# Layer 0 of a two-layer sequence model: recurrence on two h buffers, norms issued between the gates, half of the squares on GpSimd

### What is the reference?

```
x = x + L0_attn(layernorm(x))     # the recurrence, below
x = x + L0_ffn(layernorm(x))      # 1024 -> 4096 -> 1024, weights fake-quantised by max|W|, plus LoRA, gelu
x = x + L1_attn(layernorm(x))     # token shift, k/v/r products, wkv scan, output product
x = x + L1_ffn(layernorm(x))      # three 1024 x 1024 products, tanh

# L0_attn, on xn = layernorm(x):
k = xn @ Wz + bz
log_coeffs = -softplus(k)
log_values = -softplus(-k) + log_g(xn @ Wh + bh)
h = exp(a_star + cumlogsumexp(log_values - a_star)),  a_star = cumsum(log_coeffs)   # h_t = c_t h_{t-1} + (1-c_t) g_t
out = layernorm(h) * gamma + beta + xn

# fake_quant_weight(W):
scale = max(abs(W)) / 127
Wq = clip(round(W / scale), -128, 127) * scale
```

### Which lines change?

- h of even and odd tiles goes to two buffers. The second lies where the second weight of the product chain and the staging buffers of the maxima were, so these move: the maxima now go by chunks of 0.5 MB through four buffers (two by two given up as LN1 of tiles 2 and 3 needs their place; in tile 3 two other buffers of 0.5 MB are used).
- Gates of one tile and norms of the tile before are issued in one order, group by group (`step`). The gate products of group m+1 are issued ahead of the VectorE part of group m. After tile 3 a fifth round of steps does the norms of tile 3, between the first feed-forward products of tiles 0 and 1.
- The norms of h and x1 read mean and inverse deviation from PSUM (two pairs of banks are set apart, four banks go round); scale and bias of h's norm move from ScalarE into VectorE operations. The bias of X is added on ScalarE after the feed-forward product that follows.
- In the statistics of h and x1 every second square is made on GpSimd, and in those of LN1 all squares are on ScalarE (tile 0 as before). SQC and SQQ have three buffers.
- LN1 of tile 0 is on VectorE. The casting loads of Wz and Wh are in halves; the loads of A1, A2 and W1 are issued behind LN1 of tile 0, and the loads for the maxima behind Wh. The products of the three matrices move from tiles 0 and 1 to tiles 1 and 2.

```diff
-    A2b = at("A2B", oWB + 16 * KB, [P, KT, D], BF16)
+    A2b = at("A2B", oX + 32 * KB, [P, KT, D], BF16)
...
-    STA = [at("STA%d" % i, oXB + (16 + 8 * i) * KB, [P, 2 * D], F32) for i in range(2)]
-    STB = [at("STB%d" % i, oWB + (16 + 8 * i) * KB, [P, 2 * D], F32) for i in range(2)]
+    STX = [at("STX%d" % i, oXB + (16 + 4 * i) * KB, [P, D], F32) for i in range(4)]
...
-    PRW = [at("PRW%d" % i, o + 16 * KB, [P, KT, D], BF16) for i, o in ((0, oWB), (1, oWA))]
+    PRW = [at("PRW%d" % i, o + 16 * KB, [P, KT, D], BF16) for i, o in ((0, oWA), (1, oWB))]
...
-    H = at("H", oHB, [P, KT, N], F32)
+    H = [at("H%d" % i, o, [P, KT, N], F32) for i, o in ((0, oHB), (1, oWB + 16 * KB))]
...
+    SQC = [at("SQC%d" % i, o, [P, N], BF16) for i, o in enumerate((oSQ, oSQ + 2 * KB, oROW + 6 * KB))]
+    SQQ = [at("SQQ%d" % i, o + KB, [P, N], BF16) for i, o in enumerate((oSQ, oSQ + 2 * KB, oROW + 6 * KB))]
+    SQT = at("SQT", oROW + 4 * KB, [P, N], F32)
...
+    pb.add(0, 1, 2, 3)
+    pairs = ((4, 5), (6, 7))
+    pair_free = [(), ()]
...
-    wz_tok = cast_load("wz", WZb[:], WZ)
-    wh_tok = cast_load("wh", WHb[:], WH)
-    a1_tok = cast_load("a1", A1b[:], A1T)
-    a2_tok = cast_load("a2", A2b[:], A2I)
-    w1_tok = cast_load("w1", W1b[:], W1T)
-    x_in[1, 0] = load("x10", X[1][:, 0:4, :], XT[:, 1, 0:4, :])
+    wz_tok = []
+    wh_tok = []
+    for h in range(2):
+        hs = slice(h * N, (h + 1) * N)
+        wz_tok.append(cast_load("wz%d" % h, WZb[:, :, hs], WZ[:, :, hs]))
+        wh_tok.append(cast_load("wh%d" % h, WHb[:, :, hs], WH[:, :, hs]))
+    x_in[1, 0] = load("x10", X[1][:, 0:4, :], XT[:, 1, 0:4, :], wz_tok[0])
     x_in[1, 1] = load("x11", X[1][:, 4:8, :], XT[:, 1, 4:8, :])
...
+    def rows_pa(st):
+
+        act_set(LNEXP)
+        S.need(st.tok, sqt_free[0])
+        b = S.done(se.activation(SQT[:], pb.ap(st.bs), AF.Square))
+        V.need(b)
+        st.var = V.done(ve.tensor_sub(pb.ap(st.bq), pb.ap(st.bq), SQT[:]))
+        sqt_free[0] = st.var
+
+    def rows_pb(st):
+        act_set(LNEXP)
+        S.need(st.var)
+        c = S.done(se.activation(pb.ap(st.bq), pb.ap(st.bq), AF.Ln, bias=SM[:, 120:121]))
+        S.need(c)
+        return S.done(se.activation(pb.ap(st.bq), pb.ap(st.bq), AF.Exp, scale=-0.5))
+
...
-    def p1_chunk(hbm, c, col):
-        i = p1["i"]
-        p1["i"] += 1
-        early = i < 6
-        s = (STA if early else STB)[i % 2]
-        name = ("sta%d" if early else "stb%d") % (i % 2)
-        if i in (6, 7):
-            sta_free[i % 2] = p1["wb"]
-        q, k2 = c // 4, (c % 4) * 2
-        tok = load(name, s[:].rearrange("p (a d) -> p a d", a=2),
-                   hbm[q, k2:k2 + 2].rearrange("a p d -> p a d"), sta_free[i % 2])
-        V.need(tok, const_tok)
-        r = V.done(ve.tensor_reduce(MX[:, col + c:col + c + 1], s[:], AX.X, OP.max,
-                                    apply_absolute_value=True))
-        sta_free[i % 2] = r
-        p1_last[i] = r
+    p1_off = set()
+    chunks = [(w, q, k8) for w in range(2) for q in range(4) for k8 in range(8)]
...
+    def p1_load():
+        while p1_bufs and p1_next[0] < len(chunks):
+            name, ap_, tok = p1_bufs.pop(0)
+            w, q, k8 = chunks[p1_next[0]]
+            d = load(name, ap_, (WFC, WPR)[w][q, k8], tok)
+            p1_wait.append((p1_next[0], name, ap_, d))
+            p1_next[0] += 1
+
...
+    def p1_reduce():
+        if not p1_wait:
+            return
+        c, name, ap_, d = p1_wait.pop(0)
+        V.need(d, const_tok)
+        col = c % 32
+        r = V.done(ve.tensor_reduce(MX[:, col:col + 1], ap_, AX.X, OP.max, apply_absolute_value=True))
+        p1_last[name] = r
+        if name not in p1_off:
+            p1_bufs.append((name, ap_, r))
+            p1_load()
+        if c == 31:
+            fin_fc()
+        if c == 63:
+            fin_pr()
+
+    def p1_retire(*names):
+
+        p1_off.update(names)
+        while any(w[1] in p1_off for w in p1_wait):
+            p1_reduce()
+        p1_bufs[:] = [b for b in p1_bufs if b[0] not in p1_off]
 
 
...
-    def ln1_stats(t):
-        st = Stats(0)
-        for kk in range(KT):
-            stat_one(st, kk, X[t][:, kk, :], x_in[t, kk // 4], sq=("S" if kk % 2 else "G"))
-        return rows(st)
-
     tmp_free = [None]
...
-                G.need(*[p1_last[i] for i in range(6) if i in p1_last])
+                G.need(p1_last["stx%d" % (2 * t - 4)], p1_last["stx%d" % (2 * t - 3)])
             b = G.done(ge.tensor_mul(XB[t][:, js, :], TMP[:], bc(rs[:], 2)))
             tmp_free[0] = b
             xn_tok[t, j] = b
-            G.need(b)
+        row_free[0] = (b,)
+        for j in range(4):
+            js = slice(2 * j, 2 * j + 2)
+            G.need(xn_tok[t, j])
             y_tok[t, j] = G.done(ge.tensor_add(X[t][:, js, :], X[t][:, js, :], XB[t][:, js, :]))
-        row_free[0] = (b,)
 
     cv_free = [None, None]
...
-    def gates(t, m):
-        Tq.need(wz_tok, wh_tok, *[xn_tok[t, j] for j in range(4)])
+    h_free = [(), ()]
...
+    car_tok = [None]
+    zh_tok = [None]
+
+    def gate_front(t, m):
         ms = slice(m * P, (m + 1) * P)
+        Tq.need(wz_tok[m // 4])
         bz = pb.take(Tq)
         for kk in range(KT):
+            Tq.need(xn_tok[t, kk // 2])
             ins = te.matmul(pb.ap(bz), WZb[:, kk, ms], XB[t][:, kk, :], start=(kk == 0), stop=(kk == KT - 1))
         tz = Tq.done(ins)
+        Tq.need(wh_tok[m // 4])
         bh = pb.take(Tq)
         for kk in range(KT):
             ins = te.matmul(pb.ap(bh), WHb[:, kk, ms], XB[t][:, kk, :], start=(kk == 0), stop=(kk == KT - 1))
...
+        front[t, m] = (bh, th, c, s)
+
+    def gate_back(t, m):
+
+        bh, th, c, s = front[t, m]
+        i = m % 2
         V.need(th, s)
         g = V.done(ve.scalar_tensor_tensor(SG[i][:], pb.ap(bh), DR[:, 8 + m:9 + m], SG[i][:], OP.add, OP.max))
         pb.give(bh, g)
         V.need(g, c)
         u = V.done(ve.scalar_tensor_tensor(SG[i][:], CG[i][:], 1.0, SG[i][:], OP.subtract, OP.mult))
-        V.need(u, *h_free[0])
+        V.need(u, car_tok[0], *h_free[t % 2])
         init = 0.0 if t == 0 else CAR[:, m:m + 1]
-        cv_free[i] = V.done(ve.tensor_tensor_scan(H[:, m, :], CG[i][:], SG[i][:], init, OP.mult, OP.subtract))
-        zh_tok[0] = th
-        return cv_free[i]
-
-    zh_tok = [None]
-
...
-    def layer0(t, sth, sc):
...
+    sub2_tok = {}
+    st1 = {}
+    sth = {}
+    st2 = {}
+    x1_tok = {}
+    HALF = (slice(0, 4), slice(4, 8))
+
...
+    def x1_stats(t, kks):
+        if t not in st2:
+            st2[t] = Stats(pair=t % 2)
+        for kk in kks:
+            stat_one(st2[t], kk, X[t][:, kk, :], x1_tok[t, kk], sq=("G" if kk % 2 else "S"))
...
+    def h_sub(t):
+        h = H[t % 2]
+        st = sth[t]
+        V.need(st.tok, car_tok[0])
+        for hs in HALF:
+            st.sub = V.done(ve.tensor_sub(h[:, hs, :], h[:, hs, :], bc(pb.ap(st.bs), 4)))
+
+    def h_scale(t, rt):
+        h = H[t % 2]
+        st = sth[t]
+        V.need(st.sub, rt)
         for m in range(KT):
-            sc[m] = gates(t, m)
-            if t < 2:
-                comp_step()
-                comp_step()
+            st.mul = V.done(ve.scalar_tensor_tensor(h[:, m, :], h[:, m, :], SM[:, 16 + m:17 + m],
+                                                    pb.ap(st.bq), OP.mult, OP.mult))
+        pair_free[t % 2] = (st.mul,)
+
+    def h_add(t):
+        h = H[t % 2]
+        V.need(sth[t].mul)
         for m in range(KT):
-            stat_one(sth, m, H[:, m, :], sc[m])
-        if t + 1 < NT:
-            rt = ln1_stats(t + 1)
-            ln1_norm(t + 1, rt)
-        layer0(t, sth, sc[KT - 1])
-    while fill_list:
-        fill(1)
-
+            V.need(y_tok[t, m // 2])
+            x1_tok[t, m] = V.done(ve.scalar_tensor_tensor(X[t][:, m, :], h[:, m, :], SM[:, 24 + m:25 + m],
+                                                          X[t][:, m, :], OP.add, OP.add))
+
+    def x1_sub(t):
+        h = H[t % 2]
+        st = st2[t]
+        V.need(st.tok, x1_tok[t, KT - 1])
+        for hs in HALF:
+            st.sub = V.done(ve.tensor_sub(h[:, hs, :], X[t][:, hs, :], bc(pb.ap(st.bs), 4)))
+        sub2_tok[t] = st.sub
+
+    def x1_scale(t, rt):
+        h = H[t % 2]
+        st = st2[t]
+        V.need(st.sub, rt)
+        for hs in HALF:
+            xh_tok[t] = V.done(ve.tensor_mul(XB[t][:, hs, :], h[:, hs, :], bc(pb.ap(st.bq), 4)))
+        pair_free[t % 2] = (xh_tok[t],)
+        h_free[t % 2] = (xh_tok[t],)
+
+    def add_b(t):
+
+        S.need(sub2_tok[t])
+        for m in range(KT):
+            e = S.done(se.activation(X[t][:, m, :], X[t][:, m, :], AF.Identity, bias=SM[:, 32 + m:33 + m]))
+        x2_tok[t] = [e] * KT
+
+
+    st = Stats(pair=1)
+    for kk in range(KT):
+        stat_one(st, kk, X[0][:, kk, :], x_in[0, kk // 4], sq=("S" if kk % 2 else "G"))
+    rows_pa(st)
+    V.need(st.tok, x_in[0, 0], x_in[0, 1])
+    for hs in HALF:
```

(245 more changed lines are left out.)

80 lines of the change are left out of this document (41 added, 39 removed).

### What does the profiler show before the change?

One profiled execution on the slowest core, in us unless ns is written; L12 is line 12 of the kernel. 1 busy time (PEld: TensorE's weight loads), 2 busy tenths in 40 slices (PEclk: granted clock), 3 DMA queues, 4 the chain that ended last, 5 costly groups with the idle time before them and its releaser, 6 DMA issues.

```text
span 1741.7 us, 14727 instructions; the slowest of 8 cores (1729.6 to 1741.7 us)
## 1 busy us (share of the span) xinstructions
PE 1107.9 (64%) x4548; PEld 441.9 (25%) x4548; DVE 928.9 (53%) x1262; ACT 558.7 (32%) x890; POOL 198.2 (11%) x112
## 2 busy tenths in 40 slices
PE   1096178065075108999999999925657755754954
PEld 0041033021021003444444444412213212221421
DVE  0132652754357555533534431287578588587763
ACT  2036245256155402121222212302421531623423
POOL 1502700802500000000000000001000110110110
PEclk7597589567576557999999999967768866877978
DMA  9910212410021264311311324210000100100101
GB/s 224 207 29 0 73 73 84 157 73 1 24 97 48 97 217 133 109 49 37 97 61 61 98 67 90 49 49 1 0 1 1 49 1 0 49 1 0 49 1 48
DMA packets 25755, 109.01 MB, mean 63 GB/s; under 512 B 2000, under 2 KB 2128, under 8 KB 23376
## 3 DMA queue, kind: packets, MB, share of 16 engines
q1 hardware_dynamic: 20656, 88.15, 14.9%
q0 software_dynamic: 5024, 19.92, 6.8%
HBM read 117.51 MB, written 10.49 MB: 73 GB/s over the span
## 4 chain that ended last, share of the span: by engine, by line
PE 42%; DVE 23%; issue 12%; ACT 11%; DMA 9%; POOL 3%; DVEq 0%; SPq 0%; ACTq 0%; POOLq 0%
PE PS L575 13%; PE PS L591 12%; DMA STA<-WFC 3%; DVE XB L643 3%; PE PS L408 3%; ACT SQC L247 3%; PE PS L761 3%; DMA STB<-WFC 2%; ACT SQQ L249 2%; PE PS L797 2%; DVE MX L295 2%; DVE ALF L726 2%; PE PS L258 2%; DMA STB<-WPR 2%; PE PS L463 2%
## 5 line engine op out<-in xcount | busy, mean ns | idle before, releaser
L258 PE MATMUL PS<-SQC,ONES 128*128 128x512 bf16 x160 | 83.6, 523 | 238.5 <-ACT SQQ L249 222.1
L575 PE MATMUL PS<-XB,FCW 128*128 128x512 bf16 x1024 | 226.3, 382 | 1.9 <-DVE PRW L346 1.9
L591 PE MATMUL PS<-HM,PRW 128*128 128x512 bf16 x1024 | 223.9, 379 | 1.1 <-DVE PRW L346 1.1
L579 ACT ACTIVATE HM<-PS,SM,QS 128x512 bf16<-128x512 f32 x128 | 99.8, 780 | 356.6 <-PE PS L575 356.6
L595 DVE SCALAR_TENSOR_TENSOR X<-PS,QS,X 128x512 f32<-128x512 f32 x128 | 93.2, 748 | 159.4 <-PE PS L591 159.3
L575 PEld LDWEIGHTS PS<-XB,FCW 128*128 128x128 bf16 x1024 | 99.9, 98 | 126.7 <-issue 9.7
L591 PEld LDWEIGHTS PS<-HM,PRW 128*128 128x128 bf16 x1024 | 99.5, 98 | 123.8 <-issue 5.4
L463 PE MATMUL PS<-XB,WZB 128*128 128x512 bf16 x256 | 71.9, 432 | 91.7 <-POOL XB L447 68.3
L687 PE MATMUL PS<-XB,WKB 128*128 128x512 bf16 x256 | 67.8, 413 | 95.7 <-DVE XB L643 95.7
L247 ACT ACTIVATE SQC<-X 128x512 bf16<-128x512 f32 x128 | 79.5, 623 | 139.7 <-DVE X L765 66.3
L761 PE MATMUL PS<-XB,WOB 128*128 128x512 bf16 x256 | 64.4, 418 | 74.6 <-POOL XB L751 74.6
(11 more groups left out here) (108 smaller groups left out, 1686.5 us busy)
## 6 DMA issues: line engine op xcount, KB each, us to landing
STG<-WFC SPq DMA_DIRECT2D x32, 512.0 KB, 3.6
STB<-WPR SPq DMA_DIRECT2D x16, 1024.0 KB, 5.7
STG<-WPR SPq DMA_DIRECT2D x32, 512.0 KB, 3.9
STB<-WFC SPq DMA_DIRECT2D x10, 1024.0 KB, 6.1
X<-XT SPq DMA_DIRECT2D x8, 1024.0 KB, 14.4
YT<-X SPq DMA_DIRECT2D x8, 1024.0 KB, 3.9
STA<-WFC SPq DMA_DIRECT2D x6, 1024.0 KB, 17.0
WZB<-WZ POOLq DMA_DIRECT2D x1, 2048.0 KB, 30.6
```

The source lines that it names most:

```text
L258: te.matmul(pb.ap(st.bs), ONES[:], SQC[i][:], start=(kk == 0), stop=(kk == KT - 1))
L575: ins = te.matmul(pb.ap(b), FCW[q % 2][:, kk, m * P:(m + 1) * P], XB[t][:, kk, :], start=(kk == 0), stop=(kk == KT - 1))
L579: e = S.done(se.activation(HM[i][:, m, :], pb.ap(b), AF.Gelu, bias=SM[:, 88 + 8 * q + m:89 + 8 * q + m], scale=QS[:, 0:1]))
L591: ins = te.matmul(pb.ap(b), PRW[q % 2][:, kk, m * P:(m + 1) * P], HM[i][:, kk, :], start=(kk == 0), stop=(kk == KT - 1))
```

### What were the times without the change?

| | before |
|---|---|
| time, median of 3 runs | 1746.6 us (1744.38 to 1754.24) |
| profiled execution, its own time | 1742.77 us |
| its span on the slowest core | 1741.7 us (cores 1729.6 to 1741.7) |
| mean granted TensorE clock of the cores | 0.795 to 0.824 |
| busy, share of the span: TensorE, VectorE, ScalarE, GpSimd | 64%, 53%, 32%, 11% |
| chain that ended last: TensorE, VectorE, no visible wait, ScalarE, DMA | 42%, 23%, 12%, 11%, 9% |

### What did the forecast say?

The prediction took order to bound layer 0, with VectorE becoming the nearest limit: 413 us at 75% busy, plus 35 and about 22, ends near 470, not 696. So 1746.6 - 226 = 1520 us, range 1455 to 1605.

### Did it help?

The kernel now needs 6.2% less time.

The changed kernel took 1634.5 and 1643.2 us, against 1745.5 us (median) before: a ratio of 0.938, 95% interval 0.931 to 0.945. The kernel is faster by about 6%, less than half of the 226 us that were forecast.

A forecast was written before the change was run, and what follows sets the result against it.

The forecast's parts named there:

- the 226 us that were forecast: Whole kernel: layer 0's end point moves from about 696 us to near 470, a gain of 226 us.
- Layer 0 is bound by order and no engine is the limit: Layer 0, 0 to 666 us: one h buffer forces gates and norms to alternate; VectorE is busy only 306 us.
- Gates may begin near 35 us: Start of layer 0: without a 17 us chunk wait and GpSimd's LN1 of tile 0, gates begin near 35, not 88.
- VectorE's work stays at about 310 us: Layer 0: VectorE takes over scale, bias and LN1 of tile 0 but loses some contention, so about 310 us.
- VectorE will be 75% busy: Layer 0: VectorE becomes the nearest limit, kept from full by in-order waits, table loads and maxima streaming; 413 us.
- 22 of norm chain at the end: End of layer 0: about 22 us of norm chain in which VectorE starves.
- layer 0 ends near 470: End of layer 0: near 470 us, with the first feed-forward products of two tiles done; before, about 696.
- Maxima streaming and table loads will cost some: Layer 0: two-buffer streaming of the maxima in tile 3 and more table loads help keep VectorE at 75% busy.
- The feed-forward block gives nothing back: Behind layer 0: the feed-forward block is bound by TensorE and gives back none of the 226 us gain.
- Strongest way to be slower: Layer 0: chained queues make five rounds over 130 us each, ending near 700, kernel 1755 us; slower given 0.03.

### Why was the prediction wrong in size and right in direction?

The kernel became about 100 us faster (1742.8 to 1643.2 us in the profiled executions), and the main cause lies at the two ends of layer 0, not in its middle.

- *The start, 50 us.* Gates start at 37.9 us and not at 88.3, since LN1 of tile 0 (the layer norm ahead of the gates) no longer waits for a weight chunk and runs on VectorE.
- *The end, 67 us.* Between the last group of gate products and the first product with the second feed-forward weight lie 99 us and not 166. Most of the maxima of the second feed-forward weight, which stood there in a row of loads and reductions, are now taken during the gates: they had 52 of the 166 us of the chain and have 13 of the 99. The other 28 us were not taken apart; the first feed-forward products are now issued between the norms of the last tile.
- *The middle, 10 us lost.* Here gates and norms were to overlap. It took in 37 us of VectorE's reductions for the maxima (66.9 us and not 29.4), and squares given to GpSimd held TensorE. With the squares back on ScalarE the middle took 405.6 us and not 456 (446 before), with the maxima thinned 426.

The start and the end are read from the two traces. The middle was tested. With only the squares of h and x1 put back on ScalarE, layer 0 ended at 546.0 us and not at 592.9, and the kernel took 1605.4 and 1609.0 us. With norms issued first and gates after, and all these squares on ScalarE, layer 0 ended at 593.3: the new order brings about what the squares on GpSimd cost. That holds against an order in which the reductions for the maxima stand in a row ahead of the gates (one wait of TensorE of 46.7 us); against another order its worth is not known.

The points of the prediction:

- *Layer 0 is bound by order and no engine is the limit.* Right. After the change VectorE is busy 331 of 593 us and still no engine is full.
- *Gates may begin near 35 us.* Right: 37.9.
- *VectorE's work stays at about 310 us.* Slightly low: 331 us were busy up to the first product with the second feed-forward weight, against 320 before up to the same point. That is not the miss.
- *VectorE will be 75% busy, so its 310 us take 413, plus 35 at the start and 22 of norm chain at the end: layer 0 ends near 470.* The 75% are the step that failed. VectorE was 56% busy, and layer 0 ended at 593 us, 123 later. Nothing in the rows supported 75%: before it had been 46% up to 666 us, and the figure left out what is queued in front of what. Taking causes away brought 96 of the 123 us. Putting the squares of h and x1 back on ScalarE brought 46.9 us alone, cutting LN1 on GpSimd short 58.6 alone, thinning the maxima to a sixteenth of the weights 39.6 alone, all three 95.9 (the first two remove the same holds). Part of this is work and not order, since VectorE's work fell from 331 to 250 us with all three. VectorE was then 50% busy, and 61% with the squares alone put back, so no kernel here came near 75%. The 27 us left are not settled. One candidate was not tried: the first squares of tile 0 wait on GpSimd behind a casting load that the change split in two, and the first statistics matmul comes at 23.1 us and not at 9.6.
- *Maxima streaming and table loads will cost some.* Right in kind: the maxima cost 40 us. Table loads in layer 0 rose from 10 to 22, of 1.28 us each, 15 us more work on ScalarE; what of it lies on the critical path was not measured.
- *The feed-forward block gives nothing back.* Nearly: it took 451 us and not 445, and the whole stretch behind layer 0 gave back 6.8 of 106.5 us. Six of the sixteen chunks of the second weight quarter were quantised before that stretch in the kernel before and none in the changed one; their 12 small matmuls took 2.8 us. The rest is not explained.
- *Strongest way to be slower: gates, squares on GpSimd and maxima loads chained one behind another.* This mechanism was at work, but only in part: TensorE stood 25.6, 27.1 and 10.2 us behind squares that waited for LN1 on GpSimd. It should have moved the central value, not only the tail. The sum given for it does not carry its 1755 us either: five rounds of 130 us after a start of 35 end at 685, earlier than the 696 of the kernel before.

The clock did not eat the gain: TensorE's granted clock up to the first product with the second feed-forward weight was 0.77, where it had been 0.69 before. It still falls behind holds: after TensorE had stood still for 25.6 us (to 99 us), eight gate products took 3.41 us, which is the level of 1.2 GHz, against 1.73 us at 2.4 GHz where TensorE had been kept busy. What these slow stretches cost was not tested by itself.

### What carries over to other kernels?

Before work is given to an idle engine, look at what that engine's queue holds ahead of it at that moment, and at what stands behind the consumer in the queue of the next engine: a 1 us square behind 30 us of other work stopped TensorE for 26 us. When overlap is forecast, don't multiply a busy time by a hoped-for share; list for each round the instruction that arrives last. And when a gain is measured, read it by stretches: here it lay at the two ends, while in the middle the new order brought about what the squares on GpSimd cost.

### What did the runs show of the hardware?

GpSimd and VectorE slowed each other, depending on where VectorE's operands lie. VectorE's timeline of the kernel with squares on ScalarE, just before LN1 starts on GpSimd (at 67.2 us) and during it:

```profile
66.17 0.69 DVE L543 SCALAR_TENSOR_TENSOR SG<-CG,SG 128x512 f32<-128x512 f32 x1
66.97 1.23 DVE L546 TENSOR_TENSOR_SCAN H<-CG,SG 128x512 f32<-128x512 f32 x1
...
76.58 1.19 DVE L347 TENSOR_REDUCE MX<-STX 128x1 f32<-128x1024 f32 x1
77.69 0.73 DVE L540 SCALAR_TENSOR_TENSOR SG<-PS,DR,SG 128x512 f32<-128x512 f32 x1
78.53 0.82 DVE L543 SCALAR_TENSOR_TENSOR SG<-CG,SG 128x512 f32<-128x512 f32 x1
79.46 3.18 DVE L546 TENSOR_TENSOR_SCAN H<-CG,SG 128x512 f32<-128x512 f32 x1
```

The scan and the product of two SBUF tiles (`L546`, `L543`) took 1.23 and 0.69 us alone; during LN1 the scans took 2.96 to 3.19 and the products 0.82 to 2.84 us. The operation with one operand in PSUM (`L540`) stayed at 0.73 to 0.75 us, and the reduction of one tile at 1.19. GpSimd's own operations in this LN1 took 2.34 to 3.14 us. The Trainium skill, "SBUF — State Buffer", section "Who interferes with whom", says that a VectorE instruction with two SBUF inputs contends with a GpSimd instruction that reads SBUF, and that one with a single SBUF input outside the 2-port modes doesn't; the trace agrees. Reading the mean and the inverse deviation from PSUM, which the change does for the norms, belongs to the kind that was not slowed. In the changed kernel two such products ran while GpSimd did LN1 of tile 2, and took 2.2 us each; the mean of all eight is 2.27:

```profile
249.77 4.45 DVE L613 TENSOR_TENSOR XB<-H,PS 128x2048 bf16<-128x2048 f32 x2
```
